# Dense stages of a gated Flamingo block: another order and another layout of PSUM

### What does this kernel compute?

```python
def reference(...):
    x = x + tanh(g_xattn[0]) * L0_xattn(layernorm(x), ctx_1024)      # stage A
    x = x + tanh(g_ffn[0])   * L0_ffn(layernorm(x))                  # stage B
    x = x + tanh(g_xattn[1]) * L1_xattn(layernorm(x), ctx, ctx)      # stage C
    x = x + tanh(g_ffn[1])   * L1_ffn(layernorm(x))                  # stage D
    return x                                   # x, ctx_1024: 64 x 64 x 128, float32

L0_xattn: logits = context @ Wg + bg; the 2 best of 8 experts, softmax weights;
          out = sum over them of weight * (relu(x @ W1[e] + b1[e]) @ W2[e] + b2[e])
L0_ffn:   scores = sigmoid(h @ gate_w.T); sc = scores + gate_bias
          8 groups of 4: group score = sum of its 2 best; the 4 best groups stay; of them the 8 best experts
          weight = scores / sum * 2.5;  g = silu(h @ w_gate[e].T), u = h @ w_up[e].T   (32 experts, width 64)
          routed = sum over e of (g * u * weight[e]) @ w_down[e].T;  one shared expert of width 128, no weight
L1_xattn: 16 heads of 8; softmax(Q K' / sqrt(8)) V over the 64 places of one sequence; @ W_O + b_O
L1_ffn:   gelu(x @ ternary(W1).T + b1) @ ternary(W2).T + b2     (width 512)
```

### What does the change do?

The same sums are computed. The pipeline has one more body and is written out instead of looped, and each body now holds parts of four chunks: B, C, D and E (`i` to `i - 3`). The routing of the next chunk (norm, transposes, scores, weights), the query, key and value projections, the last quarter of the attention, the output projection and the output product of stage D stand among the pairs, at the pair numbers in `S`. Behind the pairs stay three quarters of stage C's scores, softmax and weighted values, and stage D's hidden layer with its gelu. The four steps of scores use three sets of two PSUM banks in place of one of four; gate, up and spread of a pair use four banks in place of six; the small steps use three banks in turn in place of one. The down product now takes the activations as the stationary operand, so that its result needs no transposes. Some subtractions and the addition of stage A's results move from VectorE to GpSimd, the ranking of groups uses the instructions that find the eight largest values, and gelu is computed once, with its 16-bit half made by a copy.

The core of the diff (of the loops only the new lines; the lists of GpSimd, of the norms, of the masks and of most steps' banks are left out):

```diff
@@ -436,41 +437,41 @@
-        SLOTS = dict(ctx=4, norm_C=1, T_C=6, q=8, k=10, norm_D=7, T_D=13, norm_B=16,
-                     weigh=13)
-        SLOTS_ALONE = dict(SLOTS, ctx=0, norm_C=0, T_C=4, q=6, k=0, norm_D=1, T_D=9)
...
+        S = dict(scores0=16, probs_T3=0, weighted=(1, 1), heads_norm=(1, 1), norm_C=0, rstd_C=0,
+                 normalise_C=2, T_C=3, C_hi=4, C_lo=3, q_pe=5, q_act=6, q_lo=7, ctx_hi=0, ctx_lo=1, k_pe=6,
+                 k_act=8, k_lo=7, masks=11, v_pe=8, v_dve=8, gelu_hi=0, gelu_lo=2, d_out=5, d_update=5, o_T=4,
+                 o_hi=5, o_lo=5, project=6, c_update=7, norm_D=7, rstd_D=7, normalise_D=9, T_D=11, D_hi=11,
+                 D_lo=14, weigh=4, combine=5, norm_B=6, rstd_B=6, normalise_B=8, T_B=10, B_hi=10, B_lo=10,
+                 route=12, score=12, groups=12, mask=13, top=13, comb_T=15, comb_hi=14, comb_lo=14, gather=8)
...
+        GU, SPREAD = (ps4[:, 2, :], ps4[:, 0, :], ps4[:, 3, :]), ps4[:, 1, :]
+        SC = (ps2, ps4[:, 2:4, :], ps4[:, 0:2, :], ps2)
+        M = (ps_misc[:, :], ps2[:, 0, :], ps2[:, 1, :])
+        BANK = dict(T_C=1, o_T=0, d_out=2, q=1, project=0, k=2, v=0, T_B=0, T_D=1, route=0, comb_T=0)
+        H_BANK = (ps_misc[:, :], ps4[:, 0, :], ps4[:, 1, :], ps_misc[:, :])
+        def m(use):
+            return M[BANK[use]]
+        def o_bank(p):
+            return (ps_misc, ps_out)[p % 2]
+        def g_bank(n):
+            return GU[2 * (n % NP) % 3]
+        def u_bank(n):
+            return GU[(2 * (n % NP) + 1) % 3]
+        def head_pair(n):
+            bank, half, pair = n // 4, n % 4 // 2, n % 2
...
+            def combine(c):
+                for k in range(TOP):
+                    pool.wait_ge(a_weighed, TOP * c + (k + 1))
+                    if k == 1:
+                        pool.wait_ge(a_half_added, c + 1)
+                    pool.tensor_tensor(xchunk(c), a_yg[:, k, :, :], xchunk(c), ALU.add)\
+                        .then_inc((a_half_added, a_x_done)[k], 1)
...
             def silu(c, e):
-                act.wait_ge(b_g_ready, NP * c + e + 1)
-                at_least(act, b_u_used, NP * c + max(e - 1, 0))
-                act.activation(b_silu[:, e % 2, :], ps4[:, e % 2, :], ACT.Silu, scale=1.0 / WSCALE)\
+                n = NP * c + e
+                act.wait_ge(b_g_ready, n + 1)
+                at_least(act, b_u_used, n - 1)
+                act.activation(b_silu[:, n % 2, :], g_bank(n), ACT.Silu, scale=1.0 / WSCALE)\
                    .then_inc(b_silu_ready, 1)
             def act_hi(c, e):
-                act.wait_ge(b_act_ready, NP * c + e + 1)
-                at_least(act, b_down_done, NP * c + max(e - LAG, 0))
-                act.activation(b_ah[:, e % (LAG + 1), :], b_act[:, e % 2, :], ACT.Copy).then_inc(b_ah_ready, 1)
...
             def gelu(c, k):
                 act.wait_ge(d_h_ready, FC * c + k + 1)
                 at_least(act, d_gl_ready, FC * (c - 1) + k + 1)
+                act.activation(d_g[:, k, :], H_BANK[k], ACT.Gelu, bias=fb1_col[:, k:k + 1])\
+                   .then_inc(d_g_ready, 1)
+            def gelu_hi(c, half):
+                act.wait_ge(d_g_ready, FC * c + 2 * half + 2)
                 at_least(act, d_y_ready, c)
-                act.activation(d_g[:, k, :], ps4[:, k, :], ACT.Gelu, bias=fb1_col[:, k:k + 1])
-                act.activation(d_gh[:, k, :], ps4[:, k, :], ACT.Gelu, bias=fb1_col[:, k:k + 1])\
+                act.activation(d_gh[:, 2 * half:2 * half + 2, :], d_g[:, 2 * half:2 * half + 2, :], ACT.Copy)\
                    .then_inc(d_gh_ready, 1)
...
+            for i in range(NC + 3):
+                B, C, D, E = i, i - 1, i - 2, i - 3
                 for e in range(NP):
                     if has(B):
...
+                        if (B, e) != (0, 0):
+                            silu(B, e)
                         if e >= 1:
                             act_hi(B, e - 1)
+                    if has(E) and S["gelu_hi"] <= e < S["gelu_hi"] + 2:
+                        gelu_hi(E, e - S["gelu_hi"])
+                    if has(D):
+                        if e == S["probs_T3"]:
+                            probs_copy(D, 3)
+                        if e == S["o_hi"]:
+                            o_hi(D)
                     if has(C):
...
+                        if e == S["normalise_C"]:
+                            normalise(nC, C)
+                        if e == S["C_hi"]:
+                            norm_hi(nC, C)
+                        if e == S["ctx_hi"]:
                             ctx_hi("C", C)
...
+                        if e == S["q_act"]:
                             query(C)
...
+                        if e == S["k_act"]:
                             key(C)
                     if has(D):
...
+                        if e == S["normalise_D"]:
                             normalise(nD, D)
...
+                        if e == S["D_hi"]:
                             norm_hi(nD, D)
...
+                    if has(B + 1):
+                        if S["weigh"] <= e < S["weigh"] + TOP:
+                            weigh(B + 1, e - S["weigh"])
+                        if e == S["normalise_B"]:
+                            normalise(nB, B + 1)
+                        if e == S["B_hi"]:
+                            norm_hi(nB, B + 1)
+                        if e == S["score"]:
+                            score(B + 1)
+                        if e == S["comb_hi"]:
+                            comb_hi(B + 1)
+                if has(D):
+                    for k in range(FC - 1):
+                        gelu(D, k)
                 if has(B):
                     act_hi(B, NP - 1)
...
+                if has(D):
+                    gelu(D, FC - 1)
                 if has(C):
                     exps(C, 0)
...
                     exps(C, 1)
                     probs_copy(C, 0)
...
+                    probs_copy(C, 1)
                     exps(C, 2)
...
+                    probs_copy(C, 2)
                     exps(C, 3)
...
             def pair(c, e):
                 n = NP * c + e
                 dve.wait_ge(b_silu_ready, n + 1)
-                dve.wait_ge(b_gu_ready, n + 1)
-                TT(b_su[:, e % 2, :], ps4[:, 2 + e % 2, :], b_silu[:, e % 2, :], ALU.mult).then_inc(b_u_used, 1)
-                dve.wait_ge(b_u_used, n + 1)
-                at_least(dve, b_al_ready, NP * c + max(e - 1, 0))
-                TT(b_act[:, e % 2, :], ps2[:, e % 2, :], b_su[:, e % 2, :], ALU.mult).then_inc(b_act_ready, 1)
+                dve.wait_ge(b_up_ready, n + 1)
+                if e < PAIRS:
+                    TT(b_su[:, n % 2, :], u_bank(n), b_silu[:, n % 2, :], ALU.mult).then_inc(b_u_used, 1)
+                    dve.wait_ge(b_u_used, n + 1)
+                    dve.wait_ge(b_spread_ready, PAIRS * c + e + 1)
+                    at_least(dve, b_al_ready, n - 1)
+                    TT(b_act[:, n % 2, :], SPREAD, b_su[:, n % 2, :], ALU.mult).then_inc(b_act_ready, 1)
+                else:
+                    at_least(dve, b_al_ready, n - 1)
+                    STT(out=b_act[:, n % 2, :], in0=u_bank(n), scalar=1.0 / WSCALE, in1=b_silu[:, n % 2, :],
+                        op0=ALU.mult, op1=ALU.mult).then_inc(b_act_ready, 1)
+                    dve.wait_ge(b_act_ready, n + 1)
+                    dve.engine_nop().then_inc(b_u_used, 1)
             def b_update(c):
-                dve.wait_ge(b_y_ready, c + 1)
-                STT(out=xchunk(c), in0=ps_misc[:, :].rearrange("p (j d) -> p j d", d=P),
+                dve.wait_ge(b_down_done, NP * (c + 1))
+                STT(out=xchunk(c), in0=ps_out[:, :].rearrange("p (j d) -> p j d", d=P),
...
             def shift(c, p):
...
+                s = SC[p][:, :, :].rearrange("p b (h s) -> p b h s", s=SEQ)
+                top = c_max[:, p % 2, :].rearrange("p (b h) -> p b h", b=2)
+                at_least(dve, c_shift_ready, BP * c + p - 1)
                 dve.wait_ge(c_s_ready, BP * c + p + 1)
...
+                chain(dve.tensor_reduce(top, s, AX.X, ALU.max))
                 chain.sync()
                 at_least(dve, c_pT_ready, BP * c + p - 1)
...
+                TT(c_p[:, p % 2, :].rearrange("p (b h s) -> p b h s", b=2, s=SEQ), s,
+                   top.unsqueeze(3).to_broadcast([P, 2, HEADS // 2, SEQ]), ALU.subtract).then_inc(c_shift_ready, 1)
...
+            for i in range(NC + 3):
+                B, C, D, E = i, i - 1, i - 2, i - 3
                 chain.restart()
...
                 for e in range(NP):
...
                     if has(B):
                         pair(B, e)
...
+                    if has(D):
+                        for p in (2, 3):
+                            if e == S["heads_norm"][p - 2]:
+                                heads_norm(D, p)
+                        if e == S["o_lo"]:
+                            o_lo(D)
+                        if e == S["c_update"]:
+                            c_update(D)
+                        if e == S["norm_D"]:
```

(209 more changed lines are left out.)

525 lines of the change are left out of this document (163 added, 362 removed).

### What does the profiler show before the change?

The page is one execution under the profiler, slowest core; times in us unless marked ns, Lnnn a source line. Parts: engine busy times, 40 slices in busy tenths (PEclk is TensorE's granted clock), DMA queues, the critical chain, the costliest instruction groups (busy, mean ns, idle before and its releaser), DMA issues.

```text
span 940.0 us, 18846 instructions
## 1 busy us (share of the span) xinstructions
PE 739.0 (79%) x6268; PEld 447.5 (48%) x6268; DVE 655.7 (70%) x1385; ACT 511.4 (54%) x936; POOL 418.5 (45%) x411
## 2 busy tenths in 40 slices
PE   5049898980696998997897898799789979986493
PEld 5037777770232336435543643553374355454371
DVE  3985788661665787688689688858968886773622
ACT  2736766651452554565565655646655656744442
POOL 5548776614451750472383166138315613522012
PEclk9999999996697897898899899879969978997567
DMA  8413543441000000000010010001001000000000
GB/s 304 147 51 89 169 132 78 72 58 42 21 1 0 27 9 2 18 17 2 12 34 3 2 36 9 0 11 33 0 0 33 11 0 11 13 1 12 2 1 23
DMA packets 32066, 34.89 MB, mean 37 GB/s; under 512 B 5152, under 2 KB 26144, under 8 KB 31232
## 3 DMA queue, kind: packets, MB, share of 16 engines
q1 hardware_dynamic: 27456, 24.71, 8.5%
q0 software_dynamic: 4544, 9.32, 4.8%
HBM read 24.70 MB, written 9.31 MB: 36 GB/s over the span
## 4 chain that ended last, share of the span: by engine, by line
PE 34%; issue 23%; DVE 22%; POOL 10%; ACT 6%; DMA 3%; ACTq 1%; SPq 0%; DVEq 0%; POOLq 0%; another core or an unknown queue 0%
PE ps L1556 6%; PE ps L1557 5%; PE ps L1558 5%; POOL b_al L632 4%; PE ps L1706 3%; PE ps_out L1556 2%; POOL stage L691 2%; POOL w L697 2%; DVE stage L1237 2%; DVE b_su L1376 2%; ACT a_r L815 2%; PE ps_out L1788 2%; PE ps_out L1557 2%; PE ps_out L1558 2%; ACT stage L834 2%
## 5 line engine op out<-in xcount | busy, mean ns | idle before, releaser
L632 POOL TENSOR_TENSOR b_al<-b_act,b_ah 128x512 f16<-128x512 f32 x136 | 159.3, 1172 | 201.8 <-ACT b_ah L861 186.9
L1376 DVE TENSOR_TENSOR b_su<-ps,b_silu 128x512 f32<-128x512 f32 x136 | 93.5, 688 | 57.3 <-PE ps L1706 28.4
L855 ACT ACTIVATE b_silu<-ps 128x512 f32<-128x512 f32 x136 | 80.0, 590 | 82.9 <-PE ps L1558 75.0
L861 ACT ACTIVATE b_ah<-b_act 128x512 f16<-128x512 f32 x136 | 85.0, 625 | 66.2 <-DVE b_act L1379 66.2
L668 POOL DMA_INDIRECT a_rows<-x_rows,slot_token x78 | 94.5, 1212 | 46.9 <-issue 18.2
L697 POOL TENSOR_TENSOR w<-w 128x512 f16<-128x512 f32 x32 | 36.8, 1154 | 175.8 <-ACT w L905 175.8
L1379 DVE TENSOR_TENSOR b_act<-ps,b_su 128x512 f32<-128x512 f32 x136 | 94.0, 692 | 5.5 <-POOL b_al L632 0.8
L691 POOL DMA_INDIRECT stage<-y_slots,idx_now x64 | 66.3, 1036 | 13.5 <-issue 9.8
L815 ACT ACTIVATE a_r<-ps,b1T 128x256 f32<-128x256 f32 x156 | 61.3, 476 | 19.4 <-PE ps L1558 15.2
L1788 PEld LDWEIGHTS ps_out<-cbuf,w 128*64 128x64 f32 x1024 | 65.4, 157 | 11.3 <-issue 6.8
L1788 PE MATMUL ps_out<-cbuf,w 128*64 128x18 f32 x1024 | 68.7, 226 | 0.0
(11 more groups left out here) (310 smaller groups left out, 1984.8 us busy)
## 6 DMA issues: line engine op xcount, KB each, us to landing
y_slots<-a_y SPq DMA_DIRECT2D x39, 128.0 KB
stage<-a_w SPq DMA_DIRECT2D x2, 1024.0 KB, 11.2
x_rows<-a_rows SPq DMA_DIRECT2D x8, 256.0 KB, 2.2
cxC_f<-ctxT SPq DMA_DIRECT2D x8, 256.0 KB, 2.9
out<-a_r SPq DMA_DIRECT2D x8, 256.0 KB, 2.2
a_rows<-x_rows,slot_token POOLq DMA_INDIRECT x78
a_r<-ctxT SPq DMA_DIRECT2D x1, 1024.0 KB, 6.2
cbuf<-ctxT SPq DMA_DIRECT2D x1, 1024.0 KB, 10.5
```

The costliest lines, as they stand in the source:

```text
L632: pool.tensor_tensor(b_al[:, e % (LAG + 1), :], b_act[:, e % 2, :], b_ah[:, e % (LAG + 1), :], ALU.subtract).then_inc(b_al_ready, 1)
L855: act.activation(b_silu[:, e % 2, :], ps4[:, e % 2, :], ACT.Silu, scale=1.0 / WSCALE)\
L861: act.activation(b_ah[:, e % (LAG + 1), :], b_act[:, e % 2, :], ACT.Copy).then_inc(b_ah_ready, 1)
L1376: TT(b_su[:, e % 2, :], ps4[:, 2 + e % 2, :], b_silu[:, e % 2, :], ALU.mult).then_inc(b_u_used, 1)
```

### What were the times without the change?

| | before |
|---|---|
| time, median of 3 runs | 941.37 us (940.7 to 944.86) |
| the profiled execution, its own time | 942.14 us |
| its span in the trace | 940.0 us |
| mean granted clock of TensorE | 0.886 |
| busy: TensorE (PE), VectorE (DVE) | 739.0 us (79%), 655.7 us (70%) |
| busy: ScalarE (ACT), GpSimd (POOL) | 511.4 us (54%), 418.5 us (45%) |

### Did it help?

Change in run time: -4.8%.

| | before | after |
|---|---|---|
| time, median | 941.04 us (939.39 to 944.86) | 898.48 us (889.49 to 898.66) |
| span of the profiled execution | 940.0 us | 896.5 us |
| mean granted clock of TensorE | 0.886 | 0.889 |

The ratio is 0.952 with a 95% interval of 0.945 to 0.958: faster by 4.8%, about half of what was forecast, and 3.5 us above the range.

What follows compares the result with a forecast made beforehand. TensorE was taken to bound the stretch of eight chunks, setting the pace in the pairs, with a dependency-bound drain. From 941 us, 60 (six full chunks), 10 (first two) and 12 (drain) come off: 859 us, between 825 and 895.

Steps and rivals of the forecast that it cites:

- the growth of the pairs: Stretch of 17 pairs in each chunk: grows from some 40 us to about 55 us, VectorE almost as full as TensorE.
- the size of the tail: Stretch behind each chunk's pairs: shrinks from about 31 us to three shifts, exponentials and transposes, about 15 us.
- the gain in a full chunk: Each of six full chunks: 70 us instead of 79.5, about 10 us less, 60 us in all.
- the drain: After the last pairs, 53 us, dependency-bound: gains a third, short round and loses perhaps 12 us.
- the tail of before: Behind the pairs in the kernel before: about 31 us (595.57 to 627.23), steps handing one chunk from engine to engine.
- the first two chunks: Start of the dense part: some 10 us gained, as routing of the next chunk no longer stands between them.
- The warning that was given as the way to a slower kernel: Pairs: TensorE waits at the single spread bank in most, 3.9 us a pair, chunk 81 us, about 950 us; chance 0.05.

### Why was the prediction wrong in size?

**The main cause of what was gained.** The change took the end of the attention (last transposes, half of the weighted values, output projection) out of the tail, the stretch behind each chunk's pairs, and put it among the pairs of the next chunk. That is a chain over TensorE, ScalarE and VectorE in which each waits for the other; among the pairs, TensorE has products to do meanwhile. With this part alone undone the kernel took 968.3 us against 898.5 with it and 941.0 before the change: 70 us, more than the whole gain, so it is the worth of this part in the changed order and not a share of the 43 us. Next comes the room for scores to run ahead of VectorE in three sets of PSUM banks, together with the order that relies on it: with a wait that takes the room away the kernel took 934.7 us. The routing among the pairs, the part that looked largest in the argument, is worth least: put back behind the pairs it gave 909.4 us. The three add up to 117 us, not 43: they were undone one at a time in lists ordered for the change. What gelu beside the exponentials, the other form of the down product and the work moved to GpSimd are worth by themselves was not tried.

**Right: the direction, and the growth of the pairs.** The forecast was 859 us, between 825 and 895, against 898.5 measured. The argument was that work leaves a tail in which engines wait for one another and lands beside products of the pairs, that the pairs grow to about 55 us and the tail shrinks. On the mean of five full bodies (one body is 17 pairs and the tail behind them) the pairs took 55.1 us (43.4 before), the tail 20.7 (37.9 before).

**Wrong: the size of the tail, 15 us forecast.** It measured 20.7. It was counted from three shifts on VectorE, of two passes of 1.2 us each, with exponentials and transposes; VectorE's list has four shifts behind the pairs, and the tail ends elsewhere: the copy of the third quarter's transposes, the last exponential (1.05 us), a table load (1.28 us) and the first silu follow one another on ScalarE, and the copy waits 4.93 us for transposes that stand last in TensorE's list. With those transposes put one place earlier the tail took 18.2 us and the kernel 879.9 us, inside the forecast range of 825 to 895 us. That edit also raised the granted clock in the tail (1.00 against 0.83 in one body), so it does not show the order alone. The list in the diff could have told this before: it puts the weighted values ahead of the transposes whose copy stands in ScalarE's list before the next body's first silu.

**Wrong: the gain in a full chunk, 10 us forecast.** The six full chunks were to give 60 us. Five whole bodies gave 5.6 us each, and behind the last chunk's pairs comes the drain and not such a tail, so that its pairs, 5.3 us longer, took back part of it: 22.7 us in all. This is the largest part of the miss. A second slip lies in the base: the tail of before was read as 31 us, from the update of x to the next pair, so that 40 and 31 made 71 of the 79.5 us; the time between the last pair's product and the update (8.2 us in that body) was in no term, and the pairs took 43.4 us rather than 40. The tail of before is 37.9 us if it begins where the pairs end, and a body took 81.3 us.

**Wrong: the drain, 12 us forecast.** From the last pair's product to the end it took 109.1 us before and 109.2 after. The last chunk still passes the same chain with no pairs beside it, at a granted clock of 0.65, and its update of x now stands behind three shifts in VectorE's list instead of two: it starts 9.5 us after the last product instead of 6.7. The time from that update to the end shrank by only 2.7 us (101.6 to 98.9). With the transposes one place earlier, the edit told above, the drain took 100.8 us.

**Too low: the first two chunks, 10 us forecast.** They gave 20.8 us with the start (2.5, 7.2 and 11.0). The reason given, that no routing stands between them, is only a part: up to the third chunk the kernel took 6.4 us longer with the routing put back behind the pairs, and 11.0 us longer with the end of the attention put back. So the sum of forecast terms, 60 + 10 + 12, stands against 22.7 + 20.8 + 0 = 43.5 us.

**The warning that was given as the way to a slower kernel came half true.** It said that VectorE's order, with routing and norms between two pairs, would make TensorE wait at the single spread bank in most pairs, to 3.9 us a pair. The spread products waited 47.4 us in all, 36.1 of it at the two pairs behind the choice of experts rather than at most of them, and a pair took 55.1 / 17 = 3.2 us. Without VectorE's choice of groups and experts (that part left out) the kernel took 847.1 us and those waits 13.0 us, so the choice costs 51 us where it stands. Splitting it over two pairs gave nothing (901.8 us, 896.6 to 907.0): TensorE then waited 3.2 us in one body, 25.2 us in all, for the weights' transposes. Whether another order hides it stays open.

### What carries over to other kernels?

Of a tail behind a pipelined loop, move first the steps that form a chain over several engines, and price the rest of the tail by its own chain through every engine's list, up to the first instruction of the next body, not by the busiest engine's share. Let stretches begin and end at the same instructions, so that they add up to the period. A stretch of small operations on one engine between two steps of the loop can cost most of its length when the other engine's next step needs a single buffer that the first one frees: here 3.68 us of waiting for 4.4 us of choosing.

### What did the runs show of the hardware?

TensorE's clock fell while its records, in which a product's end is modelled, show no gap. Its timeline in the tail of the changed kernel (the last gap before these lines, 0.97 us, ended at 730.40 us):

```profile
734.13 2.37 PE L1776 MATMUL ps_out<-cbuf,w 128*64 128x18 f32 x32
736.43 1.97 PE L1756 MATMUL ps<-ident,w 128*128 128x128 f32 x8
738.19 0.63 PE L1528 MATMUL ps<-B_hi,wgu_g 128*128 128x512 f16 x1
738.62 0.63 PE L1529 MATMUL ps<-B_lo,wgu_g 128*128 128x512 f16 x1
```

From 733.7 to 742.3 us TensorE is busy 8.60 of 8.60 us at a mean granted clock of 0.60. Before the fall it did weighted values, float32 products of 18 columns; eight transposes take 1.97 us here against 1.09 us earlier in the same tail, at the full clock. Behind them products of 512 columns start 0.43 us apart, where the pairs have 0.22 us: the levels of 1.2 and 2.4 GHz. The Trainium skill, TensorE: Matmul & The Clock Gate, section "Wait — 56ns, not 53.3ns?", gives 426.7 and 215.7 ns between products of 512 columns for the two; the trace agrees.

A change of ScalarE's table cost 1.28 us and nothing beside: the exponential ends at 740.40 us, the load runs from 740.42 to 741.70, and silu starts at 741.71. The Trainium skill, ScalarE: Activation LUTs, section "What ACT_TABLE_LOAD costs", gives 1,283 ns for the load, which the trace agrees with, and 1,380 ns more for a drain, of which this trace shows nothing; here the measurement decides.
